# A fused vision block: norm roots, weight folding and constants moved between stages

### What is the reference?

```python
x = x + neighbourhood_attention(gn(x))     # 8 heads of 16, 7 x 7 window, relative bias table
x = x + routed_attention_and_conv(gn(x))   # projections wq_proj.., then wq_a..; 5 x 5 convolution
t = tokens(x)
t = t + window_attention(ln(t))            # 4 heads, band mask
t = t + moe_gelu(ln(t))                    # 8 experts, top 2, logits from the tokens
t = t + attention(ln(t))
t = t + moe_relu(ln(t))                    # 8 experts, top 1, capacity

# the first layer:
qkv = x @ qkv_w.T + qkv_b
attn = softmax(q * hd ** -0.5 @ k_neighbours + rpb[relative positions])
out = (attn @ v_neighbours) @ proj_w.T + proj_b
```

### What was edited?

- GpSimd: the bias-column constants come before the group-average matrix, the first norm's root comes ahead of the masks, and the identity is built after the low biases. It also makes the high part of the convolution's weights, which ScalarE made before.
- TensorE: the first norm's group average runs within the bias columns. The value bias is multiplied by the projection once and added to the projection's bias, so the values are drained without a bias, by ScalarE instead of VectorE.
- The folding moves to steps 70 and 74 of the first attention (ScalarE's copies to 72 and 76). Six warm products and the turned identities stand inside the attention's first steps.
- VectorE takes the second norm's statistics tile by tile, after each tile's residual addition.
- ScalarE loads the tables of Exp and of the experts' function by explicit preloads. In the GELU layer the logits come before the second expert's low part.

```diff
+FOLD, FOLD_COPY = (70, 74), (72, 76)
 # GpSimd
-            link(pool.memset(gavg[:, :], 0.25))
-            ...            (group-average matrix, ahead of shift)
             link(pool.memset(shift[:, :, :], 0.0))
             ...
-            link(pool.memset(ident[:, :], 0.0))
-            select(ident[:, :], ...)
+            link(pool.memset(gavg[:, :], 0.25))
+            ...
             link(pool.memset(nhalf[:, :], -0.5))
+            root("g", 0, gv[:, :], grs[:, :], 1)
             link(pool.memset(rmask[:, :, :], NEG))
             ...
-            root("g", 0, gv[:, :], grs[:, :], 1)
             pool.wait_ge(*at("first_in", 16))
             ...            (low biases)
+            link(pool.memset(ident[:, :], 0.0))
+            select(ident[:, :], ...)
             ...
+            pool.wait_ge(*at("conv_in", 16))
+            copy(convw_high[:, :, :], convw[:, :, :]).then_inc(S("conv_w_high"), 1)
             split_stacks("n0")
+            pool.wait_ge(*at("conv_w_high", 1))
+            pool.tensor_tensor(convw_low, convw, convw_high, ALU.subtract)
 # ScalarE
+            act.preload_act_table(ACT.Exp)
             act.wait_ge(*at("islow_ready", 1))
             ...
-            ...            (copies of the fold, then)
-            act.activation(convw_high[:, :, :], convw[:, :, :], ACT.Copy)
+            act.wait_ge(*at("ones_cols", 1))
+            for i in range(3):
+                act.wait_ge(*at("n0_v_ps", i + 1))
+                d = vaug_heads(i)
+                act.activation(d, ps[:, i, 0:w], ACT.Copy).then_inc(S("n0_v"), 1)
             for s in range(HEADS + N0_V + 17):
                 ...
                 output_steps("n0", s - N0_V)
+                if s in FOLD_COPY:
+                    folded(FOLD_COPY.index(s))
 # expert layers
                 router_exp(pre)
+                act.preload_act_table(func)
 # TensorE
                 for jj in range(16):
+                    if part == 0 and jj == 4:
+                        group_average(0, 3)
                     ...
-            group_average(0, 3)
             bias_columns(0)
             ...
+            mm(ps[:, 3, 8:9], w0[:, 3, :], col("L0_conv_qkv_b", 2)).then_inc(S("bias_through"), 1)
             ...
-            ...            (fold, both steps)
-            pe.wait_ge(*at("fold_made", 1))
-            warm(7, 3)
-            pe.wait_ge(*at("n0_v", 3))
-            pe.wait_ge(*at("tab_ready", 6))
             for s in range(HEADS + N0_V + 17):
                 output_products("n0", s - N0_V, ...)
+                if s in FOLD:
+                    fold(FOLD.index(s))
                 if s < HEADS:
                     ...
+                    elif s < 3:
+                        pe.wait_ge(*at("n0_v", s + 1))
+                    if s == 3:
+                        warm(6, 3)
                     mm(ps[:, s % N0_S, 0:k1 - k0], qr[:, t % 2, h, :], kr[:, h // 2, k0:k1])
                 m = s - N0_T
+                if m == -1:
+                    pe.wait_ge(*at("tab_ready", 6))
+                    for bank in (4, 5):
+                        turn4(bank, [ident[:, :]] * 3)
-            for bank in (4, 5):
-                turn4(bank, [ident[:, :]] * 3)
             first_attention()
+            pe.wait_ge(*at("fold_made", 1))
             warm(2, 3)
 # VectorE
             def group_norm(i, bank, norm):
+                if i == 0:
                     ...    (two statistics of 512 and their aggregate)
+                else:
+                    dve.wait_ge(*at("g1_st", T))
+                    link(dve.bn_aggr(mv[:, 0, 0, :], st[:, 0, :, :]))
+            dve.wait_ge(*at("bias_through", 1))
+            dve.tensor_tensor(proj_b[:, :], ps[:, 3, 8:9], col("L0_conv_proj_b"), ALU.add)
             bias_tables(0)
             ...
-            evac_values("n0_v_ps", "n0_v", (0, 1, 2), vaug_heads, row("L0_conv_v_b"), (0, 1, 2))
-                    dve.scalar_tensor_tensor(v, ps[:, 6 + t % 2, 0:P], col("L0_conv_proj_b"), v,
+                    dve.scalar_tensor_tensor(v, ps[:, 6 + t % 2, 0:P], proj_b[:, :], v,
                                              ALU.add, ALU.add).then_inc(S("n0_add"), 1)
+                    dve.wait_ge(*at("n0_add", t + 1))
+                    dve.bn_stats(st[:, 0, t, :], v).then_inc(S("g1_st"), 1)
             ...
             x_low(0)
+            router_logits("m2", 0, 4)
             x_low(1)
-            router_logits("m2", 0, 4)
```

More of the change, by code:

```diff
@@ L70 @@
 VEC = {}
-for _name, _cols in (("n0_q_b", 4), ("n0_k_b", 4), ("n1_q_b", 4), ("n1_k_b", 4), ("L0_conv_proj_b", 1),
+for _name, _cols in (("n0_q_b", 4), ("n0_k_b", 4), ("n1_q_b", 4), ("n1_k_b", 4), ("L0_conv_proj_b", 1), ("L0_conv_qkv_b", 3),
                      ("L1_conv_bq_proj", 1), ("L1_conv_bk_proj", 1), ("L1_conv_bv_proj", 1),
@@ L96 @@
     "values_ps": [("n0_v_ps", 3), ("l1_v_ps", 2)],
-    "act_copied": [("fold_turned", 2), ("fold_made", 1), ("kv_high", 2), ("kvpad_ready", 2), ("gT_ready", 2),
+    "act_copied": [("n0_v", 3), ("fold_turned", 2), ("fold_made", 1), ("kv_high", 2), ("kvpad_ready", 2), ("gT_ready", 2),
                    ("nb_T", 2), ("m2_xT", 2), ("nd_T", 2)],
-    "dve_made": [("n0_v", 3), ("loc_sum", 1), ("loc_ready", 2),
+    "dve_made": [("loc_sum", 1), ("loc_ready", 2),
                  ("topi_ready", 1), ("l1_v", 2), ("x1_tok", 2), ("n1_tok", 2), ("g_tok", 2)],
@@ L288, in build @@
         gv = sb("gv", [P, 1])
+        proj_b = sb("proj_b", [P, 1])
         grs = sb("grs", [P, 1])
@@ L357, in halves, with vaug_heads @@
             return t[:, 0:HALF], t[:, HALF:N]
+        def vaug_heads(i):
+            v = (vedge if i == 2 else vaug[:, 4 * i:4 * i + 4])[:, :, 0:NH8 * (HD8 + 1)]
+            return v.rearrange("p t (h d) -> p t h d", h=NH8)[:, :, :, 0:HD8]
         def n0_tiles(t):
@@ L434, in _ @@
             pool.memset(rpbT[:, :, :], 0.0).then_inc(S("rpb_zero"), 1)
-            link(pool.memset(gavg[:, :], 0.25))
-            g = gavg[:, :].rearrange("p (g i) -> p g i", i=4)
-            link(select(g, [[-4, P // 4], [0, 4]], 0, 1))
-            select(g, [[4, P // 4], [0, 4]], 3, -1).then_inc(S("gavg_ready"), 1)
             link(pool.memset(shift[:, :, :], 0.0))
@@ L449, in _ @@
             pool.wait_ge(*at("shift_ready", 1))
-            link(pool.memset(ident[:, :], 0.0))
-            select(ident[:, :], [[-1, P]], 0, 1, ALU.not_equal, 1.0).then_inc(S("ident_ready"), 2)
-            pool.wait_ge(*at("ident_ready", 2))
-            link(pool.memset(nhalf[:, :], -0.5))
[L454 to L459, removed]
+            link(pool.memset(gavg[:, :], 0.25))
+            g = gavg[:, :].rearrange("p (g i) -> p g i", i=4)
+            link(select(g, [[-4, P // 4], [0, 4]], 0, 1))
+            select(g, [[4, P // 4], [0, 4]], 3, -1).then_inc(S("gavg_ready"), 1)
+            pool.wait_ge(*at("gavg_ready", 1))
+            link(pool.memset(nhalf[:, :], -0.5))
             def root(name, i, src, dst, n):
@@ L472, in token_roots @@
                 token_root(name, 1)
+            root("g", 0, gv[:, :], grs[:, :], 1)
+            link(pool.memset(rmask[:, :, :], NEG))
+            for r in range(ROWS):
+                link(pool.memset(rmask[32 * r:32 * r + 32, 0, r:r + KW], 0.0))
+            link(pool.memset(rmask[:, 1, LR - KW:LR], 0.0))
+            pool.memset(rmask[:, 2, 0:KW], 0.0).then_inc(S("rmask_ready"), 1)
+            pool.wait_ge(*at("rmask_ready", 1))
             link(pool.memset(islow[:, :], 0.0))
@@ L491, in _ @@
                 pool.wait_ge(*at("low_bias", a + 1))
+            link(pool.memset(ident[:, :], 0.0))
+            select(ident[:, :], [[-1, P]], 0, 1, ALU.not_equal, 1.0).then_inc(S("ident_ready"), 2)
+            pool.wait_ge(*at("ident_ready", 2))
             link(pool.memset(mask2[:, :], HD8 ** -0.5))
@@ L591, in _ @@
             link(pool.memset(kv_high[:, :].bitcast(F32), 0.0))
+            pool.wait_ge(*at("conv_in", 16))
+            copy(convw_high[:, :, :], convw[:, :, :]).then_inc(S("conv_w_high"), 1)
             split_stacks("n0")
+            pool.wait_ge(*at("conv_w_high", 1))
+            pool.tensor_tensor(convw_low[:, :, :], convw[:, :, :], convw_high[:, :, :].bitcast(F32),
+                               ALU.subtract).then_inc(S("conv_w_low"), 1)
             pool.wait_ge(*at("fold_turned", 2))
@@ L608, in _ @@
             pool.wait_ge(*at("bias_fold", 2))
-            pool.wait_ge(*at("conv_w_high", 1))
-            pool.tensor_tensor(convw_low[:, :, :], convw[:, :, :], convw_high[:, :, :].bitcast(F32),
-                               ALU.subtract).then_inc(S("conv_w_low"), 1)
             pool.wait_ge(*at("n0_sr", HEADS))
@@ L742, in output_steps, with folded @@
                     o_copy(name, t, 6 + t % 2)
[L745 to L753, removed]
+            act.wait_ge(*at("ones_cols", 1))
+            for i in range(3):
+                act.wait_ge(*at("n0_v_ps", i + 1))
+                d = vaug_heads(i)
+                w = d.shape[1] * P
```

(50 more changed lines are left out.)

### What did one profiled run look like?

The page is one execution under the profiler, slowest core; times in us unless marked ns, Lnnn a source line. Parts: engine busy times, 40 slices in busy tenths (PEclk is TensorE's granted clock), DMA queues, the critical chain, the costliest instruction groups (busy, mean ns, idle before and its releaser), DMA issues.

```text
span 529.2 us, 9904 instructions
## 1 busy us (share of the span) xinstructions
PE 473.0 (89%) x3723; PEld 355.1 (67%) x3723; DVE 310.4 (59%) x878; ACT 243.0 (46%) x473; POOL 132.8 (25%) x187
## 2 busy tenths in 40 slices
PE   4988999797899999996498799999999899979994
PEld 3376776433477777774287679999999544567973
DVE  3867878477966676846456753333314661467367
ACT  0857787364155655552074385555440223310630
POOL 7622218103412332321350411111200500021000
PEclk9999999889799999999699699999999999979998
DMA  7000000000000000008000001111111000000001
GB/s 292 9 2 2 1 2 1 1 2 1 1 1 1 2 0 2 3 1 317 1 2 2 20 1 40 41 41 41 41 40 43 20 0 0 1 0 1 2 1 40
DMA packets 4681, 13.49 MB, mean 25 GB/s; under 512 B 466, under 2 KB 1562, under 8 KB 4250
## 3 DMA queue, kind: packets, MB, share of 16 engines
q1 hardware_dynamic: 4634, 12.86, 6.9%
HBM read 12.34 MB, written 0.52 MB: 24 GB/s over the span
## 4 chain that ended last, share of the span: by engine, by line
PE 74%; DVE 15%; ACT 4%; issue 3%; POOL 2%; DMA 1%; DVEq 1%; POOLq 0%
PE ps L933 68%; PE ps L1076 3%; DVE tabs L1568 2%; PE ps L943 2%; DVE st L1552 1%; POOL rstd L463 1%; PE ps L1056 1%; DVE oK L1666 1%; DVE nmx L1786 1%; DMA xT<-in_xT_dram 1%; DVE arena L1690 1%; ACT arena L812 1%; DVE kr L1717 1%; PE ps L1047 1%; DVE st L1533 1%
## 5 line engine op out<-in xcount | busy, mean ns | idle before, releaser
L933 PE MATMUL ps<-kr,qr 128*128 128x512 f32 (+3 forms) x328 | 92.7, 399 | 6.4 <-DVE kr L1717 2.4
L933 PEld LDWEIGHTS ps<-kr,qr 128*128 128x128 f32 x328 | 60.9, 193 | 23.5 <-issue 6.6
L847 ACT ACTIVATE arena<-ps,first 128x512 f32<-128x512 f32 x64 | 42.6, 688 | 38.6 <-PE ps L933 38.5
L933 PEld LDWEIGHTS ps<-fw,arena 128*128 128x128 f32 x512 | 58.3, 192 | 0.6
L933 PE MATMUL ps<-fw,arena 128*128 128x128 f32 x512 | 58.3, 275 | 0.0
L799 ACT ACTIVATE pT<-ps 128x512 f32<-128x512 f32 x64 | 38.2, 597 | 39.6 <-PE ps L933 39.0
L1786 DVE TENSOR_REDUCE nmx<-ps 128x1 f32<-128x512 f32 x64 | 43.7, 685 | 21.4 <-PE ps L933 21.0
L1903 DVE SCALAR_TENSOR_TENSOR aK<-ps,cw,aK 128x128 f32<-128x128 f32 x64 | 18.0, 345 | 63.4 <-PE ps L933 63.4
L1690 DVE CUSTOM_DVE_ANT_0 arena<-ps,tabs 128x320 f32<-128x320 f32 (+1 forms) x64 | 28.8, 459 | 14.7 <-PE ps L933 14.7
L463 POOL TENSOR_TENSOR rstd<-ve,nhalf 128x4 f32<-128x4 f32 x14 | 14.2, 1014 | 92.3 <-DVE ve L1561 92.1
L933 PE MATMUL ps<-pT,tabs 128*32 128x128 f32 (+2 forms) x576 | 34.7, 293 | 0.7 <-ACT pT L799 0.7
(11 more groups left out here) (311 smaller groups left out, 948.8 us busy)
## 6 DMA issues: line engine op xcount, KB each, us to landing
fw<-in_m_w_dram SPq DMA_DIRECT2D x2, 2048.0 KB, 10.0
fw<-in_m_w_dram SPq DMA_DIRECT2D x16, 256.0 KB, 2.9
convw<-in_convw_dram SPq DMA_DIRECT2D x1, 1600.0 KB, 10.8
rows<-in_rows_dram SPq DMA_DIRECT2D x1, 584.0 KB, 6.5
xT<-in_xT_dram SPq DMA_DIRECT2D x1, 512.0 KB, 3.6
out_dram<-aK SPq DMA_DIRECT2D x2, 256.0 KB, 2.3
w<-in_w_dram SPq DMA_DIRECT2D x1, 448.0 KB, 7.4
late<-in_late_dram SPq DMA_DIRECT2D x1, 360.0 KB, 11.3
```

Source lines behind the costliest of these rows:

```text
L847: act.activation(hid(e)[:, c // 2, HALF * (c % 2):HALF * (c % 2) + HALF], ps[:, c % 4, :], func, bias=col("L2_ffn_b1", FC * e + c // 2)).t ...
L933: return pe.matmul(dst, lhsT, rhs, start=start, stop=stop, skip_group_check=True)
```

### How fast was the old version?

| | before |
|---|---|
| median of 3 runs | 531.5 us (531.05 to 532.32) |
| profiled execution: its own time / span in the trace | 531.02 us / 529.2 us |
| TensorE matmul busy | 473.0 us (89%) |
| VectorE busy | 310.4 us (59%) |
| ScalarE busy | 243.0 us (46%) |
| GpSimd busy | 132.8 us (25%) |
| chain that ended last, by engine | TensorE 74%, VectorE 15%, ScalarE 4%, issue 3%, GpSimd 2% |
| mean granted clock of TensorE | 0.958 |

### Faster or slower?

New time over old: 0.9871, so faster.

The changed kernel takes 526.96 us (median of 5 runs, 524.89 to 532.77) against 531.5 us before. That time lies inside the predicted range. Some executions of every kernel here, of the one before too (540.29 us at most) and up to five of ten in the experiments, are longer at a lower granted clock of TensorE, and the ratios given here leave these out: for the changed kernel the ratio is 0.9871, with a 95% interval of 0.9824 to 0.9918. The changed kernel's execution that was profiled first (532.77 us) had a granted clock of 0.62 and 0.53 in the third attention, which the change doesn't touch, as these two stretches of its windows show (columns after the stretch: length, busy us of TensorE, its weight loads, VectorE, ScalarE and GpSimd, then the granted clock, the DMA share and GB/s).

A forecast was written before the change was run, and what follows sets the result against it. Before the first attention, each stage waits for the one ahead; TensorE is not simply full. Summed, 6.0 + 1.1 - 1.5 - 1.0 + 1.3 = 5.9 us off 531.5 gives 525.6 us, range 521.8 to 528.8.

The forecast's parts named there:

- folding the second layer's weights: Before the first attention: the folding holds TensorE from 33.33 to 36.98 us and leaves the path, a gain of 3.65 us.
- The earlier root and the table load: Before the first attention: first norm's root made sooner and ScalarE's table load off the path, 2.3 us gained for both.
- The lead at the attention's start: First attention's start: first scores come about 6.0 us earlier.
- a loss of 1.4 us: First attention's loop and drain: 1.1 us gained by tile statistics, 1.5 lost to the folding, 1.0 to statistics inside the loop.
- The statistics by tile: Drain of the first attention: two statistics of 1.42 us become one tile's of 0.28, 1.1 us back.
- The fold cost: Drain of the first attention: the folding, cut in two, delays last value products and last projection by 1.5 us together.
- seven further statistics inside the loop: First attention's loop: seven more tile statistics take 2.0 us of VectorE; half may show, a loss of 1.0 us.
- The router's order: Router: logits ahead of the second split let ScalarE start earlier; TensorE's 1.30 us of waiting goes.

### Why was the prediction right, and which of its terms were not?

**The main cause of the gain is that folding the second layer's weights no longer stands in front of the first attention.** The prediction priced it at 3.65 us, the time from the fold's first product to the next stage's in the old trace. With the fold alone moved, the first scores came 3.44 us earlier; with the fold alone put back into the changed kernel, its attention's regular steps came 2.85 us later, out of a lead of 5.73. At the end of the second layer's stack products, the move alone was 4.45 us ahead of the kernel before, the whole change 7.62. In the least times of all runs, 530.01 us before and 524.66 with the whole change, the fold alone moved gives 2.68 us (527.33) and the fold alone put back takes 3.09 (527.75): half of the gain or somewhat more. TensorE did the same work in both places; ahead of the attention it stood still for 0.68 and 0.69 us until ScalarE's copies were done, while the next stage stood behind the fold in its list.

**The earlier root and the table load were set too high: 2.3 us forecast, 1.34 measured.** With the root, the constants' order, the group average and the table load put back into the changed kernel, its regular steps came 1.34 us later. That term of the sum was nearly 1 us too large. The norm was ready 1.5 us earlier (it starts at 9.45 instead of 10.96 us), but TensorE was in the position columns until 12.07 us before and until 11.42 after, and a small product for the value bias now stood behind them, so the stack products began at 11.86 us instead of 12.06. Most of the norm's wait had thus lain beside other work. ScalarE began at 13.95 instead of 15.42 us without the table in its way, and then waited for TensorE, as the changed kernel's timeline shows:

```profile
13.95 0.78 ACT L723 ACTIVATE pT<-ps,lowbias,islow 128x512 fp32r<-128x512 f32 x1 [11.88 <-PE ps L952]
...
15.57 0.78 ACT L723 ACTIVATE pT<-ps,lowbias,islow 128x512 fp32r<-128x512 f32 x1 [0.84 <-PE ps L952]
```

Each group of four products took 0.85 us up to 15.27 us and 0.43 us from 15.85 us on. Taking two waits away uncovered a third one that had lain just behind them. Of the 1.34 us, 0.69 is the stack products' earlier start (11.86 us against 12.55 with the start put back) and 0.63 their shorter length (15.75 us against 16.38), since the faster groups came sooner. The Trainium skill, "ScalarE: Activation LUTs", section "What ACT_TABLE_LOAD costs", gives about 1,283 ns for the load; the trace agrees with 1.28 us.

**The lead at the attention's start was still close to the forecast, 5.73 against 6.0 us,** because other parts of the change made up for these two. The fold's 2.85 to 3.43 and the start's 1.34 leave between 1.0 and 1.5 us. Other parts of the change stand there: six warm products instead of seven, three scores ahead of them so that VectorE reads those while TensorE runs the warm products, and ScalarE draining the values while VectorE still makes tables. From the second position columns to the first regular group, where the start no longer counts, it took 18.85 us with the start put back and 20.05 with the fold alone moved, so these parts together are worth about 1.2 us. No run took them apart.

**In the attention's loop and drain two costs were set too high: a loss of 1.4 us was forecast in sum, and a gain of 0.3 was measured.** The statistics by tile gave back 0.93 us (the drain took 10.12 us with them and without the fold, 11.05 before), against 1.1 forecast. The fold cost 0.60 us there (11.65 against 11.05 with the fold alone moved) and not 1.5: the drain is a chain of single tiles passed between TensorE, ScalarE and VectorE, and most of the fold's products fit in its gaps. That size is not fixed: in the trace with the start put back, where the granted clock fell to 0.52 in the drain, the same drain took 11.85 us, 1.10 more than in the changed kernel. The forecast 1.0 us for seven further statistics inside the loop was nothing: 40.58 us from the first regular group to the last before, 40.57 after. VectorE was busy 33.49 us there instead of 32.10, TensorE 39.39 and 39.41: TensorE sets the loop's length, and the added work of VectorE fell into its waiting.

**The pace behind the drain was not foreseen and is worth 1.6 us between these traces; its cause stays open.** From the group average to the end of the stack products it took 21.22 us before and 19.64 after. The row of 101 to 112 us shows the difference, before:

```profile
101.00:112.00 11.00, 9.28 (x50) 4.43 (x52) 6.70 (x15) 2.33 (x3) 0.57 (x1) 0.69 0.01 1
```

and in the changed kernel:

```profile
101.00:112.00 11.00, 11.00 (x106) 3.67 (x102) 8.56 (x14) 8.67 (x12) 0.00 (x0) 1.00 0.01 2
```

The granted clock was 0.69 there before, and 1.00 after; since it has two levels, 1.2 and 2.4 GHz, 0.69 is a stretch in part at the lower one. From the group average to the end of the stack products it was 0.87 before and 1.00 after. With the fold alone moved it was 1.00 and the time 19.62 us, the whole of the difference. But most of the difference came without the fold's products in the drain too: with the fold put back ahead of the attention the clock was 0.92 and the time 20.10 us, only 0.46 more than in the changed kernel. In the kernel before TensorE had waited 1.72 us just ahead of the group average, with the fold put back 0.83 us. The Trainium skill, "TensorE: Matmul & The Clock Gate", section "What's actually happening", says that "the default state is throttled, and activity releases the throttle". The traces agree in part: the longer of these two waits stands ahead of the longer time at the lower level, but with the start put back the clock fell to 0.52 from 95.90 to 98.70 us with the fold's products in the drain.

**The router's order gave 1.22 us, against 1.30 forecast.** In the chain of waits the long piece of the experts (99.20 us in the changed kernel) begins 311.44 - 302.58 = 8.86 us behind the first expert's first product before, and 304.24 - 296.60 = 7.64 us after. With the fold alone moved, which keeps the old order, it is 8.84 us, and 7.63 to 7.65 in the other traces with the new order. The logits now come before the second split operand, so ScalarE has its exponentials and its next table done by 298.9 us, before it has to drain four banks. No run changed this order alone; these are differences between traces.

**Part of the lead was given back at stretches of lower clock.** Of 7.62 us at the end of the stack products, 5.98 were left at the first expert's first product; from 240 to 260 us the granted clock was 0.72 against 0.82. All five traces of kernels with the change or a part of it lost lead between these two marks, 1.25 to 2.35 us; with one trace of the kernel before, it stays open whether the change brings that or that trace was a good one. In the experts' loop the long piece took 99.20 us against 97.62, with a granted clock of 0.92 from 310 to 325 us. The changed kernel's first profiled execution took 97.64 us for that loop, so this second loss is not tied to the change. With the router's 1.22 the span ends 5.7 us shorter. The sum of the prediction was 5.9. That it came so close is luck: the loop and drain turned out 1.7 us better than forecast and the pace behind them gave 1.6, neither foreseen, while the two later stretches took back 3.2. What was right for its reason is the fold ahead of the attention (3.65 us forecast, 2.85 to 3.44 measured) and the router.

### What carries over to other kernels?

Setup work that waits for its own copies cost its whole length in front of a pipelined stage here, and a fraction of it in that stage's drain, where engines hand single tiles to each other (3.4 us in front, 0.6 us in the drain, more in a trace in which the clock fell there). Before counting the removal of two waits at the head of a chain as their sum, look for the engine that becomes the next one to wait for. Compare two traces at marks that both have, stage by stage, when executions differ by more than the change does.

### What was not expected of the hardware?

Statistics of 0.29 us on an engine that is busy for 33.49 of its stage's 40.57 us cost no measurable time. The same stack products with the norm ahead of them took 21.22, 20.10 and 19.64 us at a mean granted clock of 0.87, 0.92 and 1.00, and six equal products of 128 x 128 took 0.84 us at 1.00 and 1.50 us at 0.52 in two traces. GpSimd's copy of 128 x 3200 elements took 2.86 to 2.87 us, the same as ScalarE's 2.86 before.
